# Set-up of a fused attention block reordered: weights folded first, value buffer cleared on GpSimd in two stages, maxima sent on two queues

## The chip, the cores and the metric

The kernel runs as one program on the 8 NeuronCores of a Trainium2 chip. Core c gets image c of the batch. The metric is the device time of the slowest core, in microseconds (us). A program prints one profile page for the slowest core; here that is core 7.

## What is computed

Two layers over x of shape (8, 64, 256, 256). Cut to what matters:

```python
xn  = layernorm(x over C, norm1_g, norm1_b)            # per pixel, C = 64
win = xn cut into 8x8 windows                          # 64 tokens each
q, k, v = split(win @ qkv_w + qkv_b)                   # 4 heads of 16
attn = softmax(q k^T / 4 + rel_pos_bias[rpb_table])
x1  = x + (attn v) @ proj_w + proj_b
ffn = gelu(layernorm(x1) @ ffn_w1 + ffn_b1) @ ffn_w2 + ffn_w2_b
y   = x1 + ffn + depthwise3x3(x1) + dw_b               # first layer
lf  = tanh(batchnorm(mean_hw(y) @ conv_w^T))           # 8 groups x 9 taps
out = lambda_l * ((1 + inside) * sum_k lf_k * y_shifted_k - inside * mean(y)) + (1 + lambda_h) * y
```

## The kernel before, in words

A core holds its image as two halves of 128 rows, the upper in partitions 0 to 63 (a channel each), the lower in 64 to 127. The first layer goes over 16 tiles of 8 image rows (`TILES`); a tile is four chunks (`NCH`) of 8 windows, 512 columns. The second layer runs after all tiles, since it needs the mean of y. Each engine has its instruction stream written out by hand in its own function, and nothing reorders them; they meet at semaphores (`S[...]`). A wait holds back all that stands behind it in the same stream. On VectorE each preparation goes through `chain`, which adds one to `dve_chain` and waits for it.

**Preparations.** The SP queue loads the packs `shapes`, `channels`, tile 0 of x, `hidden`, `heads` (8 small DMAs), `groups`, `bn`, then tile 1 of x. The ACT queue builds the relative position bias (`load_bias_table`): 8 DMAs into `bias_strip` (L264), a wait for all, 16 DMAs from there into `bias_t` (L271). VectorE clears its buffers (L1006 to L1018, the value buffer `v` the largest), waits for all constants, prepares masks (L1020 to L1042), waits for all of `bias_t`, casts it, and scales the weights by the gains of the layer norms (`gain_w` L1048, `gain_1` L1049). TensorE then folds the means and biases into the weights (L445 to L459). VectorE copies the folded weights out, prepares the constants of the second layer, and signals `ready` (L1076). TensorE, ScalarE and GpSimd wait for `ready` before anything else.

**Tile 0.** TensorE subtracts the channel mean (`norm_centre`, L480), ScalarE squares (L830), TensorE averages (`norm_stats`, L488), VectorE turns the result and adds epsilon (`variance`, L1088, L1089), GpSimd takes the power -0.5 (`power`, L405) and splits the result in three bf16 parts (L413 to L421), VectorE turns these (`turn_rstd`, L1095), TensorE spreads them (`norm_spread`, L496), and VectorE multiplies x by them (`apply1`, L1102). Then, for each chunk, `project_qk` (L524) and `project_v` (L537) on TensorE, `take_qk` (L839, L843) and `take_v` (L849) on ScalarE. A `guard` (L553, L559) is a first, cheap bf16 product of q and k plus bias, from which `row_max` (L1110) on VectorE takes the largest score of each row. There are 8 guards a tile and two maxima after each. Then:

```python
            max_turn(0)          # TensorE turns the maxima (L571), copy_max (L855) on ScalarE copies them
            scores(0, 0)         # waits for max_in: 8 DMAs of bring_max (L311) on the SP queue
```

**Rounds.** `rounds(T)` is the attention of tile T in four steps of 8 windows (`OCTS`): `scores` (L585, L589, L598), `Exp` on ScalarE (L900), `values` (L619), `normalise` on VectorE (L1228 to L1235), `project` (L634), `residual` (L1122). The layer norm of the next tile runs beside it. For tile 0 this is, on TensorE: centre of tile 1 (four chunks), scores 1, values 0, `norm_stats`, scores 2, values 1, `spread(0, 1, 2, 3)`, project 0, scores 3, values 2, and so on; on VectorE: `normalise(0)`, `variance`, `turn_first`, four `apply1`, `normalise(1)`. From tile 1 on, the order is another one, and the change does not touch it.

Of the kernel before, what the change touches and what calls it, by code (L numbers as in the profile page):

```python
# [12 lines left out]
C = 64  # L13
WS = 8
# [91 lines left out]
def bass_window_block(nc, a, out):  # L106
    with ExitStack() as ctx:
# [121 lines left out]
        names = """const_loaded strip_loaded bias_loaded prep_mm prep_ev dve_chain dve_prep bn_root bn_var flush_chain pool_prep ready  # L229
# [28 lines left out]
        def load_bias_table(q):  # L258


            tab = a["rpb_t"]
            for mc in range(WS):
                c0 = WS - 1 - mc
                q.dma_start(bias_strip[mc:mc + 1, :, :], tab[:, c0:c0 + WS].rearrange("(o r) c -> o r c", o=1)  # L264
                            ).then_inc(S["strip_loaded"], 16)
            q.wait_ge(S["strip_loaded"], 16 * WS)
            strip = bias_strip[:].rearrange("m (h r) c -> m h (r c)", h=NH)
            for half in range(2):
                for mr in range(WS):
                    r0, p0 = WS - 1 - mr, 64 * half + WS * mr  # L270
                    q.dma_start(bias_t[p0:p0 + WS, :, :], strip[:, :, WS * r0:WS * r0 + 64]).then_inc(  # L271
                        S["bias_loaded"], 16)

        @block.sync
        def _(sp):
# [7 lines left out]
            for name in PACKS:  # L283
                if name == "heads":
                    for i in range(8):
                        h2, s, hp = i // 4, i // 2 % 2, i % 2
                        r0 = 64 * h2 + 32 * hp + 16 * s
                        ld(packs[name][16 * i:16 * i + 16, :], a[name][r0:r0 + 16, :])
                else:
                    ld(packs[name][:], a[name])  # L290
                if name == "channels":
                    load_x(0)
            ld(bn[:, 0:4], a["bn"])

# [8 lines left out]
            def bring_max(g):  # L303
# [3 lines left out]
                for b in range(4):  # L307
                    cross, hp = b // 2, b % 2
                    for s in range(2):
# [4 lines left out]
            load_x(1)  # L314
# [76 lines left out]
        def _(pool):  # L391
# [47 lines left out]
        def _(pe):  # L439
            mm = nc.tensor.matmul  # L440

            pe.wait_ge(S["dve_prep"], 1)
            M = ps[:, 7, :]
            for s, h in halves():
                mm(ps[h, 0, 0:3 * C], centre[h, 64 * s:64 * s + 64], gain_w[h, :], start=True, stop=True)  # L445
                mm(ps[h, 1, 0:HID], centre[h, 64 * s:64 * s + 64], gain_1[h, :], start=True, stop=True)
                for k in range(3):
                    mm(ps[h, 2, k:k + 1], raw_w[h, 64 * k:64 * k + 64], cols[h, B1N:B1N + 1], start=True, stop=True)
            for k in range(HC):
                mm(ps[:, 3, k:k + 1], raw_1[0:64, 128 * k:128 * k + 128], cols[0:64, B2N:B2N + 1],  # L450
                   start=True, stop=True)
            for hp in range(2):
                last = nc.tensor.transpose(ps[:, 4, 64 * hp:64 * hp + 64],
                                           bias_t[0:64, 2 * hp:2 * hp + 2, :].rearrange("p h n -> p (h n)"),
                                           ident[0:64, 0:64])
            last.then_inc(S["prep_mm"], 1)
            pe.wait_ge(S["prep_ev"], 1)
            for s, h in halves():
                last = mm(ps[h, 2, 0:1], raw_p[h, :], vecs[h, 2:3], start=True, stop=True)  # L459
            last.then_inc(S["prep_mm"], 1)  # L460
            pe.wait_ge(S["ready"], 1)
# [111 lines left out]
            def scores(T, o):  # L573


                if o == 0:
                    pe.wait_ge(S["max_in"], 8 * 16 * (T + 1))
# [26 lines left out]
            def rounds(T):  # L604
# [37 lines left out]
                if T == 0:  # L642
                    pe.wait_ge(S["x_loaded"], 2 * 16)
                    pe.wait_ge(S["q_ready"], 8)
                    pe.wait_ge(S["v_ready"], 4)
                    norm_centre("mean1", 1, 0, lambda k: x_chunk(1, k))
                    norm_centre("mean1", 1, 1, lambda k: x_chunk(1, k))
# [166 lines left out]
        def _(act):  # L814
            actf = nc.scalar.activation
            load_bias_table(act)
# [3 lines left out]

            act.wait_ge(S["ready"], 1)
# [40 lines left out]

            for k in range(NCH):
                take_qk(0, k)
                take_v(0, k)
            residual_input(0)
            copy_max(0)
# [639 lines left out]
```

## Time and profile before

| | us |
|---|---|
| median of 3 runs | 1290.44 (1290.29 to 1290.45) |
| the profiled execution, its own time | 1290.28 |
| its span on core 7, the slowest | 1288.5 |
| spans of the 8 cores | 1282.4 to 1288.5 |

| engine | busy us | share of the span |
|---|---|---|
| PE | 1104.3 | 86% |
| DVE | 997.0 | 77% |
| ACT | 788.7 | 61% |
| POOL | 266.0 | 21% |

PE is TensorE's matmuls, PEld its weight loads, DVE VectorE, ACT ScalarE, POOL GpSimd, SP the sync engine; SPq and ACTq are the DMA issues on those two queues. Times count from the first instruction of the core. Shares over the whole span say little of a stage: here the digits of the page's 40 slices (32 us each) show PE at 1, 4 and 6 tenths in the first three and at 9 from the fifth on.

### The profile page before, as it was taken

Reading aid. Unit: us, or ns where it says so; the run is one execution under the profiler, and the core shown is the slowest. Engines: PE = TensorE matmul, PEld = TensorE weight load, DVE = VectorE, ACT = ScalarE, POOL = GpSimd, SP = SyncE. Lnnn points to the kernel's source line nnn. Section 1 sums busy time; section 2 is a strip of 40 time slices with the busy share of each in tenths; the row PEclk is TensorE's granted clock in tenths of the full one; section 3 lists DMA queues with packets and bytes.
Section 4 is the critical chain, followed back from the end, with each engine's and each line's share of the span. In section 5 each row is a group of like instructions: output and inputs, shape, how many; then the busy total and the mean of one; then the engine's idle time right before and its main releaser. Section 6 shows DMA issues by size and latency. Waiting matters only on the chain.

```text
span 1288.5 us, 38471 instructions; the slowest of 8 cores (1282.4 to 1288.5 us)
## 1 busy us (share of the span) xinstructions
PE 1104.3 (86%) x16954; PEld 535.2 (42%) x16954; DVE 997.0 (77%) x1447; ACT 788.7 (61%) x1218; POOL 266.0 (21%) x135
## 2 busy tenths in 40 slices
PE   1467999999999999999999999999999999449873
PEld 0134353535353535353535454545444445113321
DVE  5235688888888888888888888888888888686642
ACT  0143757676767676767676767676666666327664
POOL 0202132313131313131313131313131310100000
PEclk9988999999999999999999999999999999679987
DMA  4000101010001000000000000000001000469896
GB/s 91 1 3 2 37 3 35 31 35 36 35 36 35 36 34 36 35 36 34 36 34 36 34 36 34 37 34 36 35 35 35 29 9 36 100 149 204 272 271 153
DMA packets 47753, 72.06 MB, mean 56 GB/s; under 512 B 8924, under 2 KB 43364, under 8 KB 43620
## 3 DMA queue, kind: packets, MB, share of 16 engines
q1 hardware_dynamic: 43900, 52.67, 15.0%
q10 hardware_dynamic: 3688, 16.93, 3.3%
q8 instruction: 135, 2.21, 0.7%
q14 instruction: 30, 0.25, 0.1%
HBM read 34.84 MB, written 33.62 MB: 53 GB/s over the span
## 4 chain that ended last, share of the span: by engine, by line
PE 65%; DVE 16%; SPq 6%; issue 4%; DMA 2%; ACT 2%; ACTq 1%; POOL 1%; DVEq 0%; POOLq 0%
PE ps L619 10%; PE ps L707 9%; PE ps L694 9%; PE ps L598 6%; PE ps L585 5%; SPq L366 4%; PE ps L634 4%; DVE mx L1110 4%; PE ps L553 4%; PE ps L524 4%; PE ps L480 3%; PE ps L537 3%; DVE f L1128 3%; PE ps L559 3%; PE ps L496 3%
## 5 line engine op out<-in xcount | busy, mean ns | idle before, releaser
L405 POOL TENSOR_TENSOR rstd<-var,half_neg 128x32 f32<-128x32 f32 x32 | 202.2, 6318 | 806.9 <-DVE var L1089 806.9
L900 ACT ACTIVATE rows_in<-ps 128x512 f32<-128x512 f32 x256 | 132.2, 602 | 123.8 <-PE ps L598 123.6
L949 ACT ACTIVATE rows_in<-ps,hidden 128x512 f32<-128x512 f32 x256 | 156.0, 688 | 72.5 <-PE ps L694 72.4
L1110 DVE TENSOR_REDUCE mx<-ps 128x8 bf16<-128x512 f32 x256 | 162.7, 683 | 45.9 <-PE ps L559 45.9
L1128 DVE SCALAR_TENSOR_TENSOR f<-x,channels,f 128x1024 f32<-128x1024 f32 x128 | 163.0, 1281 | 10.2 <-ACT f L923 4.9
L1128 DVE SCALAR_TENSOR_TENSOR rows_in<-rows_in,channels 128x1024 f32<-128x1024 f32 x128 | 164.0, 1281 | 6.7 <-DVE rows_in L1128 0.5
L694 PE MATMUL ps<-z,w 64*128 64x512 f32 x512 | 135.3, 640 | 9.7 <-DVE z L1179 8.8
L839 ACT ACTIVATE rows_in<-ps,vecs,qmask 128x512 f32<-128x512 f32 x128 | 99.6, 778 | 70.8 <-PE ps L524 70.0
L619 PEld LDWEIGHTS ps<-rows_in,v 128*64 128x64 f32 x4096 | 124.6, 138 | 22.3 <-issue 22.3
L619 PE MATMUL ps<-rows_in,v 128*64 128x64 f32 x4096 | 133.5, 223 | 0.4 <-DVE z L1228 0.4
L1228 DVE STREAM_TRANSPOSE z<-ps 128x1024 f32<-128x1024 f32 x64 | 79.9, 1248 | 60.9 <-PE ps L619 60.7
L707 PE MATMUL ps<-rows_in,hidden 128*64 128x512 f32 x512 | 123.8, 605 | 0.0
L830 ACT ACTIVATE rows_out<-ps 128x512 f32<-128x512 f32 x128 | 69.7, 604 | 74.3 <-PE ps L480 74.3
L808 PE MATMUL ps<-rows_in,v 64*64 64x512 f32 x768 | 92.0, 636 | 18.8 <-DVE rows_out L1436 13.2
L849 ACT ACTIVATE v<-ps 64x512 f32<-64x512 f32 x128 | 75.6, 591 | 39.1 <-PE ps L537 38.4
L553 PE MATMUL ps<-bias_g,ident_bf 128*128 128x512 bf16 x256 | 83.1, 385 | 6.6 <-DVE mx L1110 1.7
L634 PE MATMUL ps<-o_sb,heads 128*128 128x512 f32 x128 | 73.4, 656 | 16.3 <-DVE x L1122 9.0
L694 PEld LDWEIGHTS ps<-z,w 64*128 64x128 f32 x512 | 44.5, 191 | 91.4 <-issue 50.6
L496 PE MATMUL ps<-rstd_rows,pick_row 128*128 128x512 bf16 x128 | 41.0, 400 | 47.0 <-DVE rstd_rows L1095 29.3
L1436 DVE SCALAR_TENSOR_TENSOR rows_out<-ps,by_c,rows_out 128x512 f32<-128x512 f32 x64 | 46.4, 747 | 42.8 <-ACT rows_out L990 16.9
L598 PE MATMUL ps<-rows_in 32*64 32x128 f32 x4096 | 78.0, 280 | 0.0
L537 PEld LDWEIGHTS ps<-w_v,rows_out 64*64 64x64 f32 x2048 | 65.7, 136 | 26.3 <-issue 23.1
(193 smaller groups left out, 1522.1 us busy)
## 6 DMA issues: line engine op xcount, KB each, us to landing
rows_out<-in_x SPq DMA_DIRECT2D x16, 1024.0 KB, 5.5
out<-rows_out SPq DMA_DIRECT2D x56, 192.0 KB
rows_in<-y_scratch SPq DMA_DIRECT2D x10, 1024.0 KB, 9.6
y_scratch<-f ACTq DMA_DIRECT2D x8, 1024.0 KB, 4.3
y_scratch<-rows_in ACTq DMA_DIRECT2D x7, 1024.0 KB, 4.5
rows_in<-y_scratch SPq DMA_DIRECT2D x3, 896.0 KB, 15.6
rows_in<-y_scratch SPq DMA_DIRECT2D x3, 768.0 KB, 17.0
max_rows<-mx_t SPq DMA_DIRECT2D x128, 4.0 KB, 1.7
```

Of the source, the lines that this page charges most:

```text
L405: return tt(rstd[:], var[:], half_neg[:], ALU.pow).then_inc(S[signal], 1)
L537: last = mm(ps[h, v_banks[k], 64 * w8:64 * w8 + 64], z1[h, 8 * k + w8, :], w_v[h, :], start=True, stop=True)
L553: mm(ps[:, bank + s, :], ident_bf[:], bias_g[:, hp:hp + 1, :].broadcast_to([128, 8, 64]), start=True, stop=False, skip_group_check=True)
L598: last = mm(ps[(upper, lower)[s ^ cross], s_bank + 2 * cross + hp, 128 * w4:128 * w4 + 128], k2[rows, w, :], q2[rows, w, :, :].rearrange(" ...
L619: last = mm(ps[64 * h2:64 * h2 + 64, o_bank + hp, 64 * w8:64 * w8 + 64], v[:, 8 * o + w8, 2 * h2 + hp, :, :].rearrange("p s e -> p (s e)") ...
L634: mm(ps[:, proj_bank, :], w_p, o_sb[:, o % 2, :], start=True, stop=True).then_inc(S["proj_mm"], 1)
L694: mm(ps[:, f_banks[j], :], w_1[h, 128 * hc:128 * hc + 128], z2[h, BANK * k:BANK * k + BANK], start=True, stop=True).then_inc(S["f1_mm"], 1)
L707: last = mm(ps[h, k % 2, :], w_2[:, hc, :], hid[:, k % 2, j, :], start=(hc == 0), stop=(hc == HC - 1))
L900: actf(prob[:, o % 2, b, :], ps[:, s_bank + b, :], ACT.Exp).then_inc(S["exp_done"], 1)
L949: actf(hid[:, k % 2, j, :], ps[:, f_banks[j], :], ACT.Gelu, bias=b_1[:, j // 2:j // 2 + 1]).then_inc(S["gelu_done"], 1)
L1110: V.tensor_reduce(mx[:].rearrange("p (a c) -> p a c", c=32)[:, 2 * (j % 2):2 * (j % 2) + 2, c0:c0 + 4], ps[:, guard_bank(k, j // 2) + j % ...
L1128: return V.scalar_tensor_tensor(dst, src[:, t // 3:t // 3 + rows, t % 3:t % 3 + IMG], taps0[:, t:t + 1], dst, ALU.mult, ALU.add)
```

## The change

What moves, part by part:

1. **Weights first.** Packs `shapes` and `channels` have a semaphore of their own, `weights_loaded`. VectorE clears only `rstd3`, `max_rows` and `pick_max`, waits for that semaphore, and does `gain_w`, `gain_1`, `mean_all` and `mean_swap`. `fold_weights` on TensorE follows at once, without the transposes of the bias, and writes other PSUM banks (4 and 5 in place of 0 and 1).
2. **No `ready` ahead of the first layer norm.** TensorE goes from `fold_weights` to the centring of tile 0; `fold_bias` (the product with `vecs`, and the two transposes of the bias) stands behind `norm_stats(1)`; TensorE waits for `ready` ahead of the first `project_qk`, ScalarE ahead of the first `take_qk`, GpSimd not at all. The other preparations of VectorE stand behind `variance(1)` (`set_up_rest`) and behind the four `apply1` (`set_up_scores`).
3. **Value buffer.** GpSimd clears `v`: for each half the part of zeros, and after `dve_prep` the ones.
4. **Loads.** The second step of the bias table moves from the ACT to the SP queue, with 8 DMAs and then one that copies the first 64 partitions to the other 64. Tile 1 of x is issued behind it and behind the landing of tile 0, `heads` last.
5. **Chunks of tile 0.** Chunks 0 and 1 are projected ahead of the first guard, and guards run two chunks behind.
6. **Maxima.** Of the 8 DMAs 4 stand on the ACT queue and 4 on SP's.
7. **Tile 1's layer norm** is centred in part before the last guard and in part after `max_copied`, squared and averaged ahead of `scores(0, 0)`; `variance` stands ahead of `normalise(0)`; `spread` stands in two halves, around `scores` 2.

```diff
 @block.sync
-            for name in PACKS:
-                ...
-                if name == "channels":
-                    load_x(0)
+            for name in ("shapes", "channels"):
+                sp.dma_start(packs[name][:], a[name]).then_inc(S["weights_loaded"], 16)
+            load_x(0)
+            for name in ("hidden", "groups"):
+                ld(packs[name][:], a[name])
             ld(bn[:, 0:4], a["bn"])
+            load_bias_table(sp)
+            sp.wait_ge(S["x_loaded"], 16)
+            load_x(1)
+            for i in range(8):
+                ...  # heads, onto heads_loaded
-            load_x(1)
             bring_max(0)
 load_bias_table
-            for half in range(2):
-                for mr in range(WS):
+            for mr in range(WS):
                 ...
+            q.wait_ge(S["bias_loaded"], 16 * WS)
+            q.dma_start(bias_t[64:128, :, :], bias_t[0:64, :, :]).then_inc(S["bias_loaded"], 16)
 @block.gpsimd
+            for s, h in halves():
+                nc.gpsimd.memset(v[h, :, :, 1 - s, :].rearrange("p w j e -> p (w j) e"), 0.0).then_inc(S["pool_prep"], 1)
+                pool.wait_ge(S["dve_prep"], 1)
+                nc.gpsimd.memset(v[h, :, :, s, HD:2 * HD].rearrange("p w j e -> p (w j) e"), 1.0).then_inc(
+                    S["pool_prep"], 1)
+                pool.wait_ge(S["pool_prep"], 4 + 2 * s)
             pool.wait_ge(S["bn_var"], 1)
             ...
-            pool.wait_ge(S["ready"], 1)
 @block.tensor
+            fold_weights()
             pe.wait_ge(S["x_loaded"], 16)
             for pair in range(2):
                 norm_centre("mean1", 0, pair, lambda k: x_chunk(0, k))
             norm_stats(1)
+            fold_bias()
             for k in range(NCH):
                 norm_spread("scale1", 0, k)
-            for k in range(NCH):
+            pe.wait_ge(S["ready"], 1)
+            for k in range(2):
                 project_qk(0, k)
                 project_v(0, k)
-                if k:
-                    guard(0, k - 1, 0)
-                    guard(0, k - 1, 1)
+            for k in range(2, NCH):
+                project_qk(0, k)
+                guard(0, k - 2, 0)
+                project_v(0, k)
+                guard(0, k - 2, 1)
+            guard(0, 2, 0)
+            guard(0, 2, 1)
             guard(0, NCH - 1, 0)
+            pe.wait_ge(S["x_loaded"], 2 * 16)
+            pe.wait_ge(S["q_ready"], 8)
+            norm_centre("mean1", 1, 0, lambda k: x_chunk(1, k))
             guard(0, NCH - 1, 1)
             max_turn(0)
+            pe.wait_ge(S["max_copied"], 1)
+            norm_centre("mean1", 1, 1, lambda k: x_chunk(1, k))
+            norm_stats(first_norm(1))
             scores(0, 0)
 rounds(0), tensor
                 else:
+                    pe.wait_ge(S["pool_prep"], 6)
+                    pe.wait_ge(S["heads_loaded"], 16 * 8)
                     values(0)
-                    norm_stats(first_norm(1))
+                    spread(0, 1)
                     scores(T, 2)
+                    spread(2, 3)
                     values(1)
-                    spread(0, 1, 2, 3)
 @block.scalar
+            for k in range(2):
+                square("mean1", 1, k)
+            copy_max(0)
+            act.wait_ge(S["max_copied"], 1)
+            for b in range(4):
+                ...
+                act.dma_start(max_rows[32 * b + 1:32 * b + 2, :]..., mx_t[p0:p0 + 16, :]).then_inc(S["max_in"], 16)
+            for k in range(2, NCH):
+                square("mean1", 1, k)
             residual_input(0)
-            copy_max(0)
 @block.vector
             variance(1)
+            set_up_rest()
             dve.wait_ge(S["rstd_ready"], 1)
             turn_rstd(1, 0)
             for k in range(NCH):
                 apply1(0, k)
+            set_up_scores()
             ... row_max x16
+            variance(first_norm(1))
```

The place that moves most is VectorE's stream ahead of the folding of the weights. Before, these are its last rows ahead of `dve_prep` (the signal behind `gain`, on which TensorE's first matmul waits); 27 rows stand ahead of them:

```order
L1041 TENSOR_TENSOR qmask<-shapes 128x2 [waits dve_chain]
L1042 COPY l1c<-channels 128x3 [waits dve_chain]
L1045 CAST bias_s<-bias_t 128x256 [waits bias_loaded,dve_chain]
L1046 TENSOR_TENSOR rows_out<-bias_t,bias_s 128x256 [waits dve_chain]
L1047 TENSOR_SCALAR bias_s<-rows_out 64x256 [waits dve_chain]
L1048 TENSOR_SCALAR gain_w<-channels 128x192 [waits dve_chain]
L1049 TENSOR_SCALAR gain<-channels 128x256 [waits dve_chain]
```

And this is the whole stream ahead of the same signal now (behind the second `mean_swap`), with the rows that follow it:

```order
L1046 MEMSET rstd 128x256
L1047 MEMSET max_rows 128x1024
L1048 MEMSET pick_max 128x64
L1050 TENSOR_SCALAR gain_w<-channels 128x192 [waits weights_loaded,dve_chain]
L1051 TENSOR_SCALAR gain<-channels 128x256
L1052 TENSOR_SCALAR mean_all<-shapes 128x128
L1054 COPY mean_swap<-mean_all 128x16 [waits dve_chain]
L1055 COPY mean_swap<-mean_all 128x16 [waits dve_chain]
L1056 CAST ident_bf<-shapes 128x128
L1057 TENSOR_REDUCE var<-shapes 128x8 [waits dve_chain]
L1060 CAST pick_row<-var 128x512 [waits dve_chain]
```

The wait for the bias table is gone from ahead of the signal, and the clears with it.

The second place is TensorE between the scores 0 and the projection of tile 0 (`max_in` is the landing of the maxima, `squared` ScalarE's squares). Before:

```order
L585 MATMUL ps<-bias_s,twice 128x512 [waits max_in]
L598 MATMUL ps<-rows_in 64x128 x32
L480 MATMUL ps<-rows_out,shapes 64x512 [waits squared,v_ready,q_ready,x_loaded]
L585 MATMUL ps<-bias_s,twice 128x512 [waits exp_done] x4
L619 MATMUL ps<-rows_in,v 64x64 [waits squared,exp_done]
L488 MATMUL ps<-rows_out,mean_all 32x512 [waits squared]
L585 MATMUL ps<-bias_s,twice 128x512 [waits exp_done] x4
```

Now:

```order
L498 MATMUL ps<-rows_out,shapes 64x512 [waits ln_read,max_copied]
L506 MATMUL ps<-rows_out,mean_all 32x512 [waits squared]
L605 MATMUL ps<-bias_s,twice 128x512 [waits max_in,dve_prep]
L618 MATMUL ps<-rows_in 64x128 x32
L605 MATMUL ps<-bias_s,twice 128x512 [waits exp_done] x4
L639 MATMUL ps<-rows_in,v 64x64 [waits exp_done,squared,heads_loaded,pool_prep]
L514 MATMUL ps<-rstd_rows,pick_row 128x512 [waits squared,rstd_rows_in] x2
L605 MATMUL ps<-bias_s,twice 128x512 [waits exp_done] x4
```

The centring and the averages of tile 1 stand ahead of the first scores, and the first spreads behind the first values.

## Rows read from the trace of the kernel before

**Rows 1.** Windows: length, busy us of PE, PEld, DVE, ACT, POOL, PEclk, DMA share, GB/s
```profile
0.00:40.00 40.00, 5.89 (x34) 4.53 (x38) 22.55 (x55) 0.00 (x0) 0.95 (x7) 1.00 0.34 73
...
88.00:93.00 5.00, 4.56 (x76) 2.41 (x80) 0.00 (x0) 0.08 (x1) 0.00 (x0) 0.50 0.00 0
```
**Rows 2.** Chain of waits from 0 to 60 us: start, length, what
```profile
8.14 5.38 DMA bias_strip<-in_rpb_t
...
24.78 1.95 DMA bias_t<-bias_strip
...
27.94 0.33 DVE gain_w L1048
...
33.67 0.33 PE ps L453 x2
...
39.76 2.06 PE ps L480 x8
41.83 1.28 ACT L830
```
**Rows 3.** Timeline of DVE, clears: start, length, line, tile, idle before
```profile
4.41 6.88 DVE L1010 MEMSET v<- 128x8192 f32 x1 [1.77 <-issue]
...
11.78 1.76 DVE L1012 MEMSET v<- 64x2048 f32 x1 [0.48 <-DVE v L1010]
```
**Rows 4.** Windows of 1 us in which the weights move, columns as in rows 1
```profile
2.00:3.00 1.00, 0.00 (x0) 0.00 (x0) 0.49 (x3) 0.00 (x0) 0.00 (x0) 1.00 0.94 262
3.00:4.00 1.00, 0.00 (x0) 0.00 (x0) 0.00 (x0) 0.00 (x0) 0.00 (x0) 1.00 1.71 291
```
**Rows 5.** DMA issues of the first 5 us: KB, us from issue to landing
```profile
rows_out<-in_x SPq DMA_DIRECT2D x1, 1024.0 KB, 8.7
channels<-in_channels SPq DMA_DIRECT2D x1, 303.0 KB
shapes<-in_shapes SPq DMA_DIRECT2D x1, 195.0 KB
```
**Rows 6.** GpSimd by line: duration ns min/median/max (memset, copy, power)
```profile
L394 POOL MEMSET zero<- x1: 124/124/124, 0.8 to 0.8; 128x32 f32 x1
...
L434 POOL COPY rows_in<-rows_in x8: 213/213/644, 1160.6 to 1244.4; 128x16 f32<-128x16 f32 x8
...
L405 POOL TENSOR_TENSOR rstd<-var,half_neg x32: 5437/6409/6412, 48.3 to 1107.5; 128x32 f32<-128x32 f32 x32
```
**Rows 7.** Timeline of GpSimd: start and first instructions, and a split step
```profile
0.24 0.10 POOL L1498 MEMSET const-float32-0.0<- 128x1 f32 x1 [0.24 <-issue]
...
53.85 0.25 POOL L413 TENSOR_TENSOR rstd<-rstd,zero 128x32 bf16<-128x32 f32 x1
```
**Rows 8.** Timelines at 160 us, a power beside DVE
```profile
160.28 6.40 POOL L405 TENSOR_TENSOR rstd<-var,half_neg 128x32 f32<-128x32 f32 x1 [15.98 <-DVE var L1089]
...
160.12 2.67 DVE L1128 SCALAR_TENSOR_TENSOR rows_in<-rows_in,channels 128x1024 f32<-128x1024 f32 x2
```
**Rows 9.** Chain of waits from 78 to 122 us
```profile
82.30 0.65 SPq L311
...
86.67 1.72 DMA max_rows<-mx_t
...
88.44 1.89 PE ps L585 x4
...
97.46 2.04 PE ps L619 x64
...
111.43 0.62 PE ps L496
...
119.27 2.02 PE ps L619 x64
```
**Rows 10.** Timeline of DVE in the chunks of tile 0
```profile
69.04 1.29 DVE L1110 TENSOR_REDUCE mx<-ps 128x8 bf16<-128x512 f32 x2 [0.83 <-PE ps L559]
...
76.80 4.88 DVE L1110 TENSOR_REDUCE mx<-ps 128x8 bf16<-128x512 f32 x8 [1.54 <-PE ps L559]
```

More of the change, by code:

```diff
@@ L308, in bring_max @@
                     cross, hp = b // 2, b % 2
-                    for s in range(2):
+                    for s in range(2 if g else 1):
                         p0 = 64 * (s ^ cross) + 32 * cross + 16 * hp
@@ L440, in _ @@
             mm = nc.tensor.matmul
[L442 to L461, printed above, removed]
+            def fold_weights():
+                pe.wait_ge(S["dve_prep"], 1)
+                for s, h in halves():
+                    mm(ps[h, 4, 0:3 * C], centre[h, 64 * s:64 * s + 64], gain_w[h, :], start=True, stop=True)
+                    mm(ps[h, 5, 0:HID], centre[h, 64 * s:64 * s + 64], gain_1[h, :], start=True, stop=True)
+                    for k in range(3):
+                        mm(ps[h, 2, k:k + 1], raw_w[h, 64 * k:64 * k + 64], cols[h, B1N:B1N + 1], start=True, stop=True)
+                for k in range(HC):
+                    last = mm(ps[:, 3, k:k + 1], raw_1[0:64, 128 * k:128 * k + 128], cols[0:64, B2N:B2N + 1],
+                              start=True, stop=True)
+                last.then_inc(S["prep_mm"], 1)
@@ new lines, in fold_bias @@
+            def fold_bias():
+                pe.wait_ge(S["prep_ev"], 1)
+                for s, h in halves():
+                    mm(ps[h, 2, 0:1], raw_p[h, :], vecs[h, 2:3], start=True, stop=True)
+                pe.wait_ge(S["bias_loaded"], 16 * WS)
+                for hp in range(2):
+                    last = nc.tensor.transpose(ps[:, 3, 64 * hp:64 * hp + 64],
+                                               bias_t[0:64, 2 * hp:2 * hp + 2, :].rearrange("p h n -> p (h n)"),
+                                               ident[0:64, 0:64])
+                last.then_inc(S["prep_mm"], 1)
@@ L576, in scores @@
                 if o == 0:
+                    if T == 0:
+                        pe.wait_ge(S["dve_prep"], 2)
                     pe.wait_ge(S["max_in"], 8 * 16 * (T + 1))
@@ L900, in _ @@
                         actf(prob[:, o % 2, b, :], ps[:, s_bank + b, :], ACT.Exp).then_inc(S["exp_done"], 1)
-                    if T == 0 and o == 0:
-                        for k in range(NCH):
-                            square("mean1", 1, k)
                     if T and o == 1:
@@ L1033, in _ @@
-            picked = var[:, 0:2]
-            for s in range(2):
-                chain(V.tensor_reduce(picked[:, s:s + 1], ident[:].rearrange("p (b r) -> p b r", r=32)[:, :, s], AX.X, ALU.add))
-                chain(V.tensor_scalar(pick_max[:, 64 * s:64 * s + 64], picked[:, s:s + 1].broadcast_to([128, 64]),
-                                      MAX_UNIT, None, ALU.mult))
-            chain(V.tensor_copy(mean_swap[:, 0:16], mean_all[:, 64:80]))
-            chain(V.tensor_copy(mean_swap[:, 16:32], mean_all[:, 48:64]))
@@ L1048, in _ @@
-            chain(V.tensor_scalar(gain_w[:], raw_w[:], cols[:, G1:G1 + 1], None, ALU.mult))
-            V.tensor_scalar(gain_1[:], raw_1[:], cols[:, G2:G2 + 1], None, ALU.mult).then_inc(S["dve_prep"], 1)
+            dve.wait_ge(S["const_loaded"], n_const[0])
+            V.tensor_scalar(bn[:, 6:7], bn[:, 3:4], BN_EPS, None, ALU.add).then_inc(S["bn_var"], 1)
             dve.wait_ge(S["prep_mm"], 1)
-            chain(V.tensor_copy(w_qk[:], ps[:, 0, 0:128]))
-            chain(V.tensor_copy(w_v[:].rearrange("p (b a d) -> p b a d", b=2, a=2),
-                                ps[:, 0, 128:192].rearrange("p (a b d) -> p b a d", a=2, b=2)))
@@ new lines, in set_up_scores @@
+            def set_up_scores():
+                chain(V.memset(f_of(0)[:, 0, :], 0.0))
+                chain(V.memset(edge_above[:], 0.0))
+                chain(V.memset(x_last[:].rearrange("p a b -> p (a b)"), 0.0))
+                dve.wait_ge(S["bias_loaded"], 16 * (WS + 1))
+                rest = z2[:, 0:256].rearrange("p (h n) -> p h n", h=NH)
+                chain(V.tensor_copy(bias_s[:], bias_t[:]))
+                chain(V.tensor_tensor(rest, bias_t[:], bias_s[:], ALU.subtract))
+                V.tensor_scalar(bias_s[64:128, :, :], rest[64:128, :, :], 2.0 ** 11, None, ALU.mult).then_inc(
+                    S["dve_prep"], 1)
@@ L1275, in _ @@
                     normalise(0)
-                    variance(first_norm(1))
                     turn_first()
```

121 lines of the change are left out of this document (61 added, 60 removed).

## The prediction

> **What bounds the kernel now.** I read the page's 40 slices first. From the fifth on TensorE is busy nine tenths of the time, so in the steady state the kernel is TensorE's, and the change leaves those tiles as they are. The first three slices are thin, so the question is how long tile 0 takes to reach that state. The windows [rows 1] say how thin: in the first 40 us TensorE works 5.89 us, VectorE 22.55, ScalarE nothing. Then the chain of waits [rows 2]: the bias table's first step lands at 13.52 us (8.14 + 5.38), its second at 26.73, only then comes `gain_w` at 27.94, the fold until 34.0, the constants, and the first centring at 39.76. VectorE's timeline [rows 3] shows that the clears (6.88 + 2 x 1.76 us for the value buffer) hide under that table. After this come three more serial stretches: the layer norm of tile 0 (39.76 to 59.66, a quarter of it one 5.44 us power [rows 6]), the maxima's transfer (82.30 to 88.39) and the layer norm of tile 1 (TensorE idle until 111.43) [rows 9]. The steady state follows whatever time the first tile ends, so I count what is gained or lost up to one mark: the end of `values(2)` of tile 0, at 119.27 + 2.02 = 121.29 us.
>
> **1. Start to first centring.** Now `gain_w` needs two packs alone, 498 KB. x, issued third on the same queue, lands at 1.66 + 8.7 = 10.4 us [rows 5]. The windows move 553 KB between 2 and 4 us [rows 4], so the packs are through at about 4, and I take 5.0 for the landing (bounds 4.0 and 10.4). VectorE's three clears (0.27, 0.91, 0.11) are over at 2.3. Then 0.32 + 0.35 + 0.23 + 2 x 0.17 and gaps, 1.4 us, and `dve_prep` comes at 6.4. The fold without its transposes is 28.70 to 33.67, 5.0 us, so the centring starts at 11.5, and x is there. Before: 39.76. **-28.3** (if the packs land only with x, -22.9).
>
> **2. Layer norm of tile 0.** The table load of 1.28 us stood behind the wait for the first centring [rows 2]; with the wait for `ready` moved behind the squares, it carries no wait and falls into ScalarE's idle time at the start. **-1.3** (0 to -1.3). Squares, averages and turn otherwise last as before (5.45 - 1.3 from centring to the last square, 2.0, 1.0), so GpSimd's power may start at 18.6. Meanwhile VectorE does the 22 steps of `set_up_rest`, by their rows 5.3 us, until 24.0, and the power and its five splits take 7.2 us, until 25.9: covered by 1.9 us. If that cover were gone each further us would be on the path. `fold_bias` needs 8 bias DMAs on SP: the first step of the table lands as before at 13.5 or a bit earlier, 8 issues of 0.7 to 0.9 end at 19.7, landing at 21, transposes at 22, before VectorE asks at 23.7. A power that starts beside a VectorE step with two buffers as input has taken 6.4 instead of 5.44 us [rows 6, 8]; `set_up_rest` starts with clears, so I take **+0.3** (0 to +1.0).
>
> **3. Value buffer on GpSimd.** VectorE's 10.4 us go, but they hid under the table, so the gain is already in item 1. New: 12,288 elements per partition on GpSimd in four clears, 4,096 ahead of `dve_prep`, 8,192 behind it, and then the small power for `bn`, 0.6 us, all ahead of the power at 18.6. The trace has no long clear on GpSimd. Lower end: 1 and 32 elements took 99 and 124 ns [rows 6, 7], 0.8 ns per element. Upper end: a split of 32 elements took 252 ns against 99, 4.9 ns per element. I take 0.86, the rate of VectorE's clear of 2,048 (1.76 us), since the lower end is the only row of the same operation and both agree: the first is over at 4.5, the rest lasts from 6.5 to 13.8, 4 us of slack, cost 0. The slack is gone at 1.35 ns per element.
>
> **4. Chunks and maxima.** From the first product to the last maximum: 59.66 to 81.68. VectorE sits idle before six of the eight pairs and works the last eight maxima in one piece [rows 10]. With two chunks projected ahead, ScalarE never waits, but the guards 0 to 3 still share one pair of banks, so each waits for the maxima before (0.83 us idle, as in rows 10). Placing each step by its row I end at 80.9, the centring of tile 1 between included: **-0.8** (0 to -2). `set_up_scores` (2.5 us) is over 5 us before the first maximum.
>
> **5. Maxima's transfer.** 8 issues of 0.57 to 0.65 us and 1.72 us of landing, 6.1 us [rows 9]. Four on each queue: 2.5 to 2.8 + 1.7 = 4.4. But TensorE now centres, ScalarE squares the last two chunks only behind its own four issues (2.8 + 1.1), and the averages (1.0 to 2.0) come after: the first scores start 4.9 to 5.9 behind the copy. The late one is not the transfer but the averages. **-0.7** (+0.3 to -1.7).
>
> **6. Round of tile 0.** Count from the first scores, S (88.44 before). The scores take 4.45 at the low clock [rows 1, 9]. The 2.2 us of centring and 1.0 of averages are gone between, but scores 1 wait for four exponentials of 0.52, so `values(0)` ends at S + 10.8 (11.1 before). The power for tile 1 has run since S + 1 and is over at S + 8.2. VectorE first has `normalise(0)`, 3.1 us, then the turn, 0.7: the spread starts at S + 14.5, where before it was S + 23.0. TensorE is idle for 3.7 us there, since the spread stands ahead of scores 2. Then spread, scores 2, spread, `values(1)`, project 0, scores 3, `values(2)` (1.0, 3.0, 1.0, 2.1, 1.1, 2.6, 2.1): S + 27.4 against S + 32.9. **-5.5** (-3 to -7.5; both ends by whether the clock falls in the gap, as in rows 1, where after idle stretches it stands at 0.50, the lower of its levels 1.2 and 2.4 GHz).
>
> **Sum.** -28.3 - 1.3 + 0.3 - 0.8 - 0.7 - 5.5 = -36.3 against the profiled execution's 1290.28 us (0.16 under the median of 1290.44): **1254.0 us**. `heads` (landing near 30), tile 1 of x (near 30) and `v` (14) are needed at 45 or later, so they cost nothing. With all ends on the good side it is 1248.
>
> **Rivals.**
>
> *A. GpSimd's clears are late.* At 2.4 ns per element (0.252 us for 32 against 0.213 for 16 in rows 6 and 7) they are over at 10.8 + 19.7 = 30.5, the power starts at 31.0 in place of 18.6: +12.4, 1266.4 us. For it: GpSimd's rows are rough. Against: the pair of clears. 0.10.
>
> *B. VectorE queues behind the clears.* In rows 8 the power lasts 0.96 us longer when it meets a VectorE step that began 0.16 us earlier and lasts 1.28: one waits for the other. If this also holds the other way, each cast, copy and `tensor_scalar` of VectorE beside a clear waits for its end: at 0.86 ns `pick_row`, `l1c` and `bn` are pushed until 13.8, the rest until 16, still ahead of 17.6; at 1.2 ns `gain_w` waits 0.9 us and the last clear ends at 17.3, so the variance comes 2.5 us late: 1256.5 us. The Trainium skill (SBUF — State Buffer, section Who interferes with whom) has the rule: VectorE in its two-port modes and GpSimd exclude each other, and the first to issue holds the ports for the whole instruction. By that rule the forecast stays at up to 0.86 ns, and at 1.2 it is this rival. 0.10.
>
> *C. The packs land late.* With x at 10.4: +5.4, 1259.4 us. The windows speak against it, the shared queue for it. 0.07.
>
> *D. The round keeps its length.* If the turn behind `normalise(0)` and a clock at 0.50 eat item 6: 1259.5 us. 0.10.
>
> *E. Slower.* GpSimd clears at the upper end, 4.9 ns: over at 21.2 + 40.5 = 61.7, power at 62.3, +43.7 against -36.3: 1297.7 us. It decides from 4.35 ns on. The pair of clears speaks against it, the long fixed shares of all GpSimd rows leave it open. 0.04, a quarter of this within 0.2% of the time before.
>
> **How the numbers follow.** Forecast 0.59, A 0.10, B 0.10, C 0.07, D 0.10, E 0.04. 0.2% (2.6 us) is about what a measurement of this kernel tells from no change. Everything but E is faster by more: faster 0.96, same 0.01, slower 0.03. The range takes in the bounds of the six items and A to D: 1248 to 1267.
>
> **What would show it.** Centring's first matmul near 11.5 us and not 17 (C); GpSimd's last clear near 14 and its power near 18.6 (A, B, E); the table load ahead of 10 us; the last maximum 21.3 us after the first product; first scores 5 to 6 us after the copy, released by the averages; the spread 14.5 us after the first scores, released by VectorE's turn. It is wrong if GpSimd's clears or the `ready` signal appear in the chain of waits, or if tile 1 shows a wait that it did not have.

## The result and the profile after

The changed kernel takes **1253.42 us** (median of 4 runs, 1253.2 to 1254.29); the kernel before, beside it, 1290.45 (4 runs, 1290.29 to 1291.14). The ratio is 0.9715, its 95% interval 0.9702 to 0.9727. The profiled execution has a span of 1251.4 us on its slowest core (core 7). The forecast was 1254.0.

The page of the changed kernel: the rows of the 40 slices for TensorE and GpSimd.

```profile
PE   4889999999989999999999999999999998539872
...
POOL 5102223232323232323130405040413120200000
```

TensorE's first slices hold a 4 and two 8s, and from the fourth on stands the 9. GpSimd's first slice is a 5: the clears and the first power now stand in the same 32 us.

The windows of the changed kernel on core 7, with the columns of rows 1: the first 40 us, and the round of tile 0 in three pieces.

```profile
0.00:40.00 40.00, 23.43 (x222) 12.93 (x222) 21.57 (x61) 11.19 (x18) 18.40 (x17) 1.00 0.28 74
```
```profile
57.00:62.00 5.00, 4.27 (x77) 1.60 (x73) 0.90 (x2) 1.44 (x4) 3.46 (x1) 0.75 0.01 3
62.00:67.00 5.00, 4.65 (x135) 3.30 (x135) 0.05 (x1) 3.05 (x7) 3.25 (x6) 1.00 0.01 3
```
```profile
70.00:78.00 8.00, 7.29 (x118) 3.88 (x120) 3.22 (x6) 1.96 (x4) 0.00 (x0) 0.59 0.01 2
```

Against [rows 1] TensorE works 23.43 us in the first 40 instead of 5.89. In the round the granted clock averaged 0.75 of full speed in the first 5 us, was 1.00 in the next, and 0.59 from 70 to 78 us, behind the idle time in the middle.

The chain of waits of the changed kernel, core 7, from 0 to 85 us: start, length, what (pieces of `issue` under 0.1 us are left out).

```profile
1.20 3.10 DMA channels<-in_channels
4.39 0.32 DVE gain_w L1050
...
10.54 3.63 PE ps L498 x16
...
17.41 0.73 DVE rows_out L1133
...
29.85 1.99 PE ps L542 x16
...
53.74 0.60 ACTq L901
54.38 1.09 ACT rows_out L857 x2
55.52 1.94 PE ps L506 x8
57.46 1.82 PE ps L605 x4
...
59.74 1.15 PE ps L618 x63
...
74.00 1.94 PE ps L618 x64
...
82.22 2.02 PE ps L639 x64
```

And TensorE's timeline of the same core where it stands idle in the round: start, length, line, operation, in brackets the idle time before and its releaser.

```profile
70.71 1.04 PE L514 MATMUL ps<-rstd_rows,pick_row 128*128 128x512 bf16 x2 [3.81 <-DVE rstd_rows L1140]
```

Where the bias table stood in [rows 2], the transfer of one pack stands, 3.10 us. Neither a clear of GpSimd nor the signal `ready` is in the chain. Between copy and scores no transfer is left: four issues of ScalarE, its two squares, and the averages, as item 5 had it. The mark, the end of `values(2)` of tile 0, is at 82.22 + 2.02 = 84.24 us instead of 121.29. On core 7 that is 37.05 us earlier, and it comes apart like this (before, from [rows 2, 6, 9, 10] and the sum's own marks; after, from the chain above and the timelines; where the chain has an instruction 0.07 us late, behind the end of the one before it, as with the centring (10.47) and the first scores (57.39), the timeline's start is taken):

| stretch, core 7 | before | after | change | forecast |
|---|---|---|---|---|
| start to first centring | 39.76 | 10.47 | -29.3 | -28.3 |
| centring to GpSimd's power | 8.57 | 7.96 | -0.6 | -1.3 |
| power to first product | 11.33 | 11.42 | +0.1 | +0.3 |
| first product to last maximum | 22.02 | 21.40 | -0.6 | -0.8 |
| last maximum to first scores | 6.76 | 6.14 | -0.6 | -0.7 |
| first scores to mark | 32.85 | 26.85 | -6.0 | -5.5 |

By the medians of the 8 cores the mark comes 35.8 us earlier. Behind it little changed: the rest of the span is 1165.7 us before and 1165.0 after (medians).

GpSimd's and VectorE's timelines of the changed kernel, core 7: start, length, line, operation, in brackets the idle time before and its releaser.

```profile
0.97 3.50 POOL L404 MEMSET v<- 64x4096 f32 x1
5.59 1.81 POOL L406 MEMSET v<- 64x2048 f32 x1 [1.11 <-DVE mean_swap L1055]
5.90 1.77 DVE L1060 CAST pick_row<-var 128x512 bf16<-128x512 f32 x1
7.45 3.68 POOL L404 MEMSET v<- 64x4096 f32 x1
7.71 0.16 DVE L1063 TENSOR_TENSOR qmask<-shapes 128x2 f32<-128x2 f32 x1
7.91 3.25 DVE L1064 COPY l1c<-channels 128x3 f32<-128x3 f32 x1
7.97 1.28 ACT L857 ACT_TABLE_LOAD   x1 [7.97 <-issue]
...
11.07 1.82 POOL L406 MEMSET v<- 64x2048 f32 x1
11.19 0.15 DVE L1066 TENSOR_SCALAR bn<-bn 72x1 f32<-72x1 f32 x1
...
14.20 1.08 ACT L857 ACTIVATE rows_out<-ps 128x512 f32<-128x512 f32 x2 [0.62 <-PE ps L498]
...
18.43 5.44 POOL L417 TENSOR_TENSOR rstd<-var,half_neg 128x32 f32<-128x32 f32 x1 [4.88 <-DVE var L1134]
...
20.16 0.48 DVE L1087 TENSOR_SCALAR twice<-shapes 64x128 f16<-64x128 f32 x2
...
25.55 0.71 DVE L1140 STREAM_TRANSPOSE rstd_rows<-rstd 128x512 bf16<-128x512 bf16 x1 [1.88 <-POOL rstd L433]
```

The clears of 4,096 elements take 3.50 us (0.855 ns each) and 3.68 us, and the last clear ends at 12.89, 0.9 us before the forecast's 13.8; the power has 4.88 us of slack. VectorE is held beside them: the cast of `pick_row` lasts until 7.67, just behind the end of the clear beside it (5.59 + 1.81 = 7.40), and the copy of three elements into `l1c` until 11.16, as the next clear does (7.45 + 3.68 = 11.13). Rival B's mechanism is there, and it costs nothing, since the path next needs VectorE at 17.41.

### The profile page after: what moved, and what is told of

The parts are those of the page before. It is cut to its first block, busy times and chain, and to the rows that moved or that the text cites. A ratio compares the mean times of both kernels' runs of the same rounds, so it can differ in the third digit from the quotient of the medians.

```text
span 1251.4 us, 38470 instructions; the slowest of 8 cores (1244.8 to 1251.4 us)
## 1 busy us (share of the span) xinstructions
PE 1105.3 (88%) x16954; PEld 534.8 (43%) x16954; DVE 990.5 (79%) x1444; ACT 788.9 (63%) x1218; POOL 275.1 (22%) x139
## 4 chain that ended last, share of the span: by engine, by line
PE 67%; DVE 17%; SPq 4%; issue 4%; ACT 2%; DMA 2%; POOL 1%; ACTq 0%; DVEq 0%
PE ps L639 10%; PE ps L723 9%; PE ps L710 9%; PE ps L618 6%; PE ps L605 5%; PE ps L654 4%; DVE mx L1155 4%; PE ps L571 4%; PE ps L542 4%; SPq L373 3%; PE ps L498 3%; PE ps L555 3%; DVE f L1173 3%; PE ps L506 3%; PE ps L577 3%
## 5 line engine op out<-in xcount | busy, mean ns | idle before, releaser
L1173 DVE SCALAR_TENSOR_TENSOR f<-x,channels,f 128x1024 f32<-128x1024 f32 x128 | 163.0, 1281 | 10.5 <-ACT f L958 4.9
## 6 DMA issues: line engine op xcount, KB each, us to landing
rows_in<-y_scratch SPq DMA_DIRECT2D x10, 1024.0 KB, 10.5
```

The source lines that it names most:

```text
L1173: return V.scalar_tensor_tensor(dst, src[:, t // 3:t // 3 + rows, t % 3:t % 3 + IMG], taps0[:, t:t + 1], dst, ALU.mult, ALU.add)
```

## The experiments

Each is one edit of the changed kernel. The first four ran on a slower chip (the kernel before took 1305.03 us there), so I read the marks of the stages for all of them; each ratio is to the kernel before on the same chip. Where an edit doesn't reach the start, the first centring still differs by up to 0.5 us from run to run, and the mark with it. On the single cores the stretch to the last maximum is 21.2 to 21.4 us wherever its order is that of the changed kernel, so 0.2 us there tells nothing. Medians of the 8 cores, us:

| kernel | first centring | power starts | product to last maximum | copy to scores | scores to mark | mark | us | ratio, 95% |
|---|---|---|---|---|---|---|---|---|
| before | 39.49 | 47.42 | 22.06 | 6.23 | 32.06 | 119.70 | 1290.45 | 1 |
| changed | 10.95 | 18.38 | 21.37 | 5.56 | 26.44 | 83.94 | 1253.42 | 0.9715 (0.9702-0.9727) |
| e1_gate | 27.38 | 35.09 | 21.28 | 5.57 | 26.53 | 100.31 | 1283.28 | 0.986 (0.9793-0.9927) |
| e2_dve_clears | 21.56 | 29.51 | 21.18 | 5.56 | 26.39 | 94.31 | 1274.55 | 0.9803 (0.9748-0.9858) |
| e3_more_clears | 11.18 | 21.35 | 21.18 | 5.56 | 26.50 | 86.53 | 1266.34 | 0.9734 (0.9675-0.9793) |
| e4_round_old | 11.07 | 18.77 | 21.39 | 4.02 | 31.68 | 88.26 | 1272.82 | 0.9786 (0.9713-0.9858) |
| e5_one_behind | 11.36 | 19.08 | 22.51 | 5.56 | 26.68 | 85.78 | 1255.19 | 0.9728 (0.9711-0.9746) |
| e6_sp_only | 11.19 | 18.47 | 21.29 | 6.28 | 27.51 | 85.38 | 1255.68 | 0.9736 (0.9718-0.9753) |
| e7_turn_first | 11.07 | 18.70 | 21.18 | 5.55 | 21.35 | 78.91 | 1249.09 | 0.9681 (0.9664-0.9699) |
| e8_scores_first | 11.43 | 19.38 | 21.37 | 5.57 | 24.31 | 81.91 | 1251.8 | 0.9709 (0.9691-0.9726) |
| e9_table_late | 11.03 | 18.92 | 21.31 | 5.56 | 26.61 | 84.54 | 1253.62 | run once |

**The gate alone.** Is item 1 the wait for the bias table, or the order of the transfers? The table's wait is put back, everything else stays:

```diff
             dve.wait_ge(S["weights_loaded"], 2 * 16)
+            dve.wait_ge(S["bias_loaded"], 16 * (WS + 1))
             ready_chain(V.tensor_scalar(gain_w[:], ...))
```

> The changed kernel with one wait put back: VectorE waits for the whole bias table ahead of gain_w. Theory (the start was bound by the gate in front of the fold, not by the amount of preparation): the table's last DMA is issued at 18.86 us in the changed kernel, so it lands near 20.9 and gain_w starts there in place of 4.39. All behind it moves by 16.5 us: 1270 us, first centring near 27.0. Rival (what was won came from the clears that left VectorE, and the table is hidden by the transfer of x and the layer norm): under 3 us.

The timeline and the chain of waits of this kernel, core 4:

```profile
18.78 2.02 DMA bias_t<-bias_t
20.94 0.32 DVE gain_w L1051
```

`gain_w` came at 21.30 (median) and the mark moved by +16.4, against +16.5 expected. So of the 28.5 us (medians) that the first centring came earlier, 16.4 are the wait. The remaining 12.1 are read from the two traces and not run one by one: the table's earlier landing gives 6.4 (`gain_w` at 21.3 instead of 27.7, medians) and the shorter way from `gain_w` to the centring the rest (6.1 us instead of 11.8).

**The clears back on VectorE.** Here they are no longer hidden under the table:

```diff
+            chain(V.memset(v[:].rearrange("p w j s e -> p (w j s e)"), 0.0))
+            for s, h in halves():
+                chain(V.memset(v[h, :, :, s, HD:2 * HD]..., 1.0))
             dve.wait_ge(S["weights_loaded"], 2 * 16)
```

GpSimd's four clears and TensorE's wait for them are taken out.

> The changed kernel with the value buffer cleared by VectorE again, ahead of gain_w. Theory: the clears (6.88 + 2 x 1.76 us and their gaps) are no longer covered by the bias table, so gain_w starts near 13.8 in place of 4.39: +9.4, 1263 us; pick_row and l1c are back at 0.43 and 0.17 us. Rival (the clears were free before and stay free, since x lands at 10 us and the fold can wait): +3 at most, 1256 us.

VectorE's timeline, core 5:

```profile
4.06 6.88 DVE L1042 MEMSET v<- 128x8192 f32 x1 [1.77 <-issue]
...
15.48 0.32 DVE L1046 TENSOR_SCALAR gain_w<-channels 128x192 f32<-128x192 f32 x1
...
16.99 0.43 DVE L1056 CAST pick_row<-var 128x512 bf16<-128x512 f32 x1
...
17.65 0.17 DVE L1060 COPY l1c<-channels 128x3 f32<-128x3 f32 x1
```

`gain_w` came at 15.5, not 13.8: I had left out the 1.77 us ahead of the long clear, which stand in [rows 3] too. The mark moved by +10.4 (expected +9.4). `pick_row` is back at 0.43 us and `l1c` at 0.17, so it is the clears beside them that hold them. With the clears left on VectorE the change would still have gained, but 10.4 us less.

**More clears on GpSimd.** Two further clears of 4,096 elements ahead of the power, to use up the slack:

```diff
                 pool.wait_ge(S["pool_prep"], 4 + 2 * s)
+            for s, h in halves():
+                nc.gpsimd.memset(v[h, :, :, 1 - s, :]..., 0.0).then_inc(S["pool_prep"], 1)
+            pool.wait_ge(S["pool_prep"], 8)
```

TensorE's wait for the clears counts the two more.

> The changed kernel with two further clears of 4096 elements on GpSimd (the zeros written once more), 7.2 us. Theory: the clears end at 12.9 and the small power at 13.5, 4.9 us ahead of the large one at 18.4, so 7.2 us more overrun the slack by 2.4: power near 20.8, 1255.8 us; VectorE's steps that read SBUF for a cast, copy or tensor_scalar beside the clears stretch to the clear's end. Rival (VectorE's held steps cost too, as the variance's tensor_scalar waits for a clear and the small power comes after that): +3 to +5.

GpSimd's and VectorE's timelines, core 7:

```profile
13.36 7.07 POOL L410 MEMSET v<- 64x4096 f32 x2
```
```profile
13.47 3.43 DVE L1080 TENSOR_SCALAR vecs<-qmask,vecs 128x2 f32<-128x2 f32 x1
16.95 0.72 DVE L1136 STREAM_TRANSPOSE rows_out<-ps 128x512 f32<-128x512 f32 x1
17.70 2.77 DVE L1137 TENSOR_SCALAR var<-rows_out 128x32 f32<-128x32 f32 x1
```

7.1 us more of clears move the power by 3.0 (median) and the mark by 2.6, expected 2.4: some 4 us vanish in the slack. The variance, 32 elements that took 0.19 us without the clears, is held for 2.77 until the clear ends, but the transpose between is not. Slack counted on GpSimd alone still gives the right sum, because the power waits for the clears anyway.

**The round as it was.** The averages of tile 1, its variance and its spreads go back to the places of the kernel before:

```diff
             norm_centre("mean1", 1, 1, lambda k: x_chunk(1, k))
-            norm_stats(first_norm(1))
             scores(0, 0)
...
                     values(0)
-                    spread(0, 1)
+                    norm_stats(first_norm(1))
                     scores(T, 2)
-                    spread(2, 3)
                     values(1)
+                    spread(0, 1, 2, 3)
```

VectorE's `variance` moves behind `normalise(0)` accordingly.

> The changed kernel with the old order in the first round: averages behind values 0, variance behind normalise 0, all four spreads behind values 1. The centring of tile 1 stays ahead of the scores. Theory: the first scores come 1.1 us earlier (4.4 us behind the copy, when the maxima land), and the round takes 31.3 us from them to the end of values 2 in place of 26.8, by the power that VectorE releases only behind normalise 0: +3.4, 1256.8 us. Rival (the idle time in the round is spent either way and only the place moves): within 1 us.

The chain of waits, core 7:

```profile
70.62 5.45 POOL rstd L417
```

The transfer over two queues takes 4.02 us from copy to scores when nothing else stands between (4.4 expected), and the round takes 31.68 instead of 26.44. The mark is 4.3 later, where I had expected 3.4. The power's 5.45 us stand in the chain again; the changed order's gain is that they run beside the scores.

**Guards one chunk behind.**

```diff
-            for k in range(2):
-                project_qk(0, k)
-                project_v(0, k)
-            for k in range(2, NCH):
+            for k in range(NCH):
                 project_qk(0, k)
-                guard(0, k - 2, 0)
                 project_v(0, k)
-                guard(0, k - 2, 1)
+                if k:
+                    guard(0, k - 1, 0)
+                    guard(0, k - 1, 1)
```

> The changed kernel with the guards of tile 0 one chunk behind the projections, as before. Theory (the maxima bound the chunks either way, as guards 0 to 3 share a pair of banks; two chunks ahead save ScalarE's and VectorE's waits alone): from the first product to the last maximum 22.0 us in place of 21.4, the mark at the end of values 2 of tile 0 0.6 us later. Rival (the chunks ahead save nothing): 21.4 again; or they save a projection per chunk, 2 us.

VectorE's maxima in the changed kernel (first block) and in this one (second), core 7:

```profile
42.64 1.29 DVE L1155 TENSOR_REDUCE mx<-ps 128x8 bf16<-128x512 f32 x2 [0.82 <-PE ps L577]
44.75 4.87 DVE L1155 TENSOR_REDUCE mx<-ps 128x8 bf16<-128x512 f32 x8 [0.83 <-PE ps L577]
```
```profile
45.23 1.29 DVE L1151 TENSOR_REDUCE mx<-ps 128x8 bf16<-128x512 f32 x2 [0.82 <-PE ps L577]
48.05 3.68 DVE L1151 TENSOR_REDUCE mx<-ps 128x8 bf16<-128x512 f32 x6 [1.53 <-PE ps L577]
52.06 1.29 DVE L1151 TENSOR_REDUCE mx<-ps 128x8 bf16<-128x512 f32 x2 [0.33 <-PE ps L577]
```

The stretch is 22.51 against 21.37, so two chunks ahead are worth 1.1 us, nearly twice what I expected; every second pair of maxima waits 1.53 us instead of 0.82 when the next chunk's products stand ahead of its guards. The intervals of the two kernels' ratios overlap, so the stretch tells this and the total does not.

**Maxima on one queue.** SP issues all eight, ScalarE none:

```diff
-                    for s in range(2 if g else 1):
+                    for s in range(2):
...
-            act.wait_ge(S["max_copied"], 1)
-            for b in range(4):
...
-                act.dma_start(max_rows[32 * b + 1:32 * b + 2, :]..., mx_t[p0:p0 + 16, :]).then_inc(...)
```

> The changed kernel with all 8 DMAs of the maxima on the SP queue. Theory (the two queues bring the landing to 4.0 us behind the copy, but the averages hold the first scores until 5.5): first scores 6.1 us behind the copy, 0.6 later, released by the DMA; the mark 0.6 later. Rival (the queues share what issues cost, and two queues give nothing): no change.

Chain of waits and windows of this kernel, core 7:

```profile
55.79 1.73 DMA max_rows<-mx_t
...
57.66 1.86 PE ps L605 x4
```
```profile
57.00:62.00 5.00, 4.34 (x72) 2.15 (x72) 0.00 (x0) 0.00 (x0) 5.00 (x1) 0.50 0.02 4
62.00:67.00 5.00, 4.24 (x76) 2.04 (x76) 0.00 (x0) 2.07 (x4) 1.44 (x6) 0.55 0.00 0
```

Copy to scores is 6.28, +0.7, as expected. The round is 1.1 longer as well, which I had not: on core 7 TensorE stood idle for 2.00 us ahead of the scores, where it works through the averages in the changed kernel, and the granted clock was 0.50 and 0.55 in these two windows against 0.75 and 1.00. The cores of this kernel run the same order and differ in the clock. Windows of core 5, whose first scores start at 58.96 us:

```profile
59.00:64.00 5.00, 4.31 (x72) 2.08 (x72) 0.00 (x0) 0.58 (x2) 4.92 (x2) 0.54 0.01 3
64.00:69.00 5.00, 4.63 (x128) 3.13 (x130) 0.00 (x0) 3.05 (x8) 1.21 (x5) 1.00 0.01 3
```

On cores 0, 2 and 5 the granted clock rose to 1.00 at 4.4 to 4.6 us behind the first scores, and the round took 26.6 to 26.7 us, as in the changed kernel. On the other five it rose only after 8.4 to 9.7 us, and the round took 27.5 to 27.9. So the longer round goes with the clock and not with the order of the work; what made the clock rise late on five cores is not shown. The mark is 1.4 later. The two queues are worth 0.7 us by themselves, and the late clock costs about 1.1 more.

**VectorE turns first.** The middle of the round is the one place where TensorE is idle for long (3.81 us). Here the turn of tile 1's factors goes ahead of `normalise(0)`, and TensorE does `values(1)` ahead of the second spreads:

```diff
-                    normalise(0)
                     turn_first()
+                    normalise(0)
...
                     scores(T, 2)
-                    spread(2, 3)
                     values(1)
+                    spread(2, 3)
```

> The changed kernel with two swaps in the first round: VectorE turns the rstd of tile 1 ahead of normalise 0, and TensorE does values 1 ahead of spread 2 and 3. Theory (in the changed kernel the power is over at 65.6 and TensorE waits from 66.9 to 70.7 for a turn that stands behind 3.1 us of normalise): spread at 67.0, project 0 near 74.1 in place of 78.8, the mark 4.5 us earlier, 1249 us. Rival (VectorE's own work after values 0, 3.1 us of normalise and 2.6 of apply, bounds project 0): 2 us or less.

The chain of waits and a window, core 7:

```profile
65.59 2.01 PE ps L639 x64
67.60 0.54 PE ps L514 x2
```
```profile
67.00:78.00 11.00, 10.34 (x268) 6.81 (x264) 8.96 (x13) 3.62 (x8) 0.00 (x0) 1.00 0.01 4
```

The gap is gone and the clock stays at 1.00 through the stretch that stood at 0.59. The round takes 21.35 us, 5.1 less, the mark comes 5.0 earlier, and the kernel takes **1249.09 us**. The interval of its ratio lies wholly under that of the changed kernel: this version is faster than both, though by the intervals narrowly (0.9699 against 0.9702); the marks say it more clearly. VectorE's swap was not run without TensorE's.

**Scores first.** The same gap filled from TensorE's side alone:

```diff
                     values(0)
-                    spread(0, 1)
                     scores(T, 2)
+                    spread(0, 1)
                     spread(2, 3)
                     values(1)
```

> The changed kernel with scores 2 ahead of spread 0 and 1, VectorE's order untouched. Theory (the 3.8 us gap of TensorE takes the 2.4 to 3.6 us of scores 2, and the clock does not fall in it): mark 3 us earlier, 1250.5 us. Rival (the gap is only moved, since the second spreads wait for the products with the first): 1 us or less.

TensorE's timeline, core 7:

```profile
71.87 0.60 PE L514 MATMUL ps<-rstd_rows,pick_row 128*128 128x512 bf16 x2 [1.38 <-DVE rstd_rows L1140]
...
74.03 3.37 PE L639 MATMUL ps<-rows_in,v 128*64 128x64 f32 x64
```

The round is 24.31, 2.1 shorter, the kernel 1251.8 us. It lies between my theory (-3) and the rival: 1.38 us of the gap remain, the second spreads wait for VectorE's products with the first (0.66 and 0.22 us), and `values(1)` runs at a lower clock, 3.37 us against 2.08. That is core 7. On cores 0, 1 and 4 the clock stayed at 1.00 through the gap, and the round took 23.3 to 23.7 us, 2.7 to 3.2 less than the changed kernel's 26.44, as I had expected; on the other five it was 0.50 for 3.4 us, and the round took 24.2 to 24.6.

**The table load behind the wait.** A wait instruction goes back ahead of ScalarE's first square, where the kernel before had the wait for `ready`; this one is for `dve_prep`, which is long there by then:

```diff
+            act.wait_ge(S["dve_prep"], 1)
             for k in range(NCH):
                 square("mean1", 0, k)
```

> The changed kernel with one more wait ahead of ScalarE's first square (on dve_prep, which is long there), so that the table load stands behind the first centring again. The prediction gave the table load's 1.28 us to the path; the profile after shows 4.8 us from the first centring to the last square against 5.5 before, as the last two squares wait for TensorE. Theory (two of the four squares run beside TensorE's second pair, so only the last wait counts): the last square ends 5.4 us after the first centring, 0.65 later than in the changed kernel, and the power 0.65 later. Rival (the whole 1.28 us is on the path): 6.1 us.

ScalarE's timeline, core 6:

```profile
13.15 1.28 ACT L857 ACT_TABLE_LOAD   x1 [13.15 <-PE ps L498]
```

The load stands behind the first centring again, and from centring to the last square it is 5.43 us, as before the change (5.43), against 4.81: the early load gives 0.62 us, not its 1.28. This kernel was run once, 1253.62 us.

## Why the prediction held, and where it did not

The total is 0.6 us from the forecast, inside the range, and on the side that had 0.96. Some of that is luck: on core 7, from which the sum was made, the start came 1.0 us better than forecast, the table load 0.7 worse, the round 0.5 better. By the medians of the 8 cores the start gained 28.5 us and the round 5.6, so what was better than forecast is mostly core 7's own: after the change its first centring (10.47) is the earliest of the eight (the latest is 12.81), and before the change its round (32.85) was the second longest. On six of the eight cores that round took 31.6 to 32.2 us, and the granted clock rose to 1.00 there 3.3 to 4.1 us behind the first scores, on core 7 after 5.0.

- **Item 1, -28.3: measured -29.3.** The mechanism is shown by e1_gate (16.4 of the 16.5 us expected) and e2_dve_clears. The packs landed 3.1 us after their issue, at 4.30 on core 7, not at 5.0 (`gain_w`, which waits for them, starts at 4.39 to 6.72 on the eight cores); x, issued behind them, did not hold them back (rival C is out). The first centring was at 10.5, not 11.5.
- **Item 2, table load -1.3: measured -0.6.** This is the mis-sized term. I took the load's whole length, but the last two squares wait for TensorE's second pair of chunks (0.62 us idle in the timeline above), so that once the load is gone TensorE ends the stretch. e9_table_late gives 0.62.
- **Item 2, power +0.3: measured 0.** The power took 5.44 us beside `set_up_rest`, which starts with clears. Between power and first product 0.1 us was lost in all. VectorE's wait ahead of its turn was 1.88 us, the forecast 1.9: this cover hides `set_up_rest` (23 steps, where the prediction counted 22) and the bias table.
- **Item 3, 0: measured 0.** 0.855 to 0.90 ns per element against 0.86 taken; e3_more_clears confirms the size of the slack. A and E are out. B's mechanism is real in part: a clear of GpSimd held a cast, a copy and two `tensor_scalar`s of VectorE about until its end, the last two in e3_more_clears. The trace agrees with the Trainium skill (SBUF — State Buffer, section Who interferes with whom) in this, and also in that the `tensor_tensor` with two inputs in SBUF (`qmask`, 0.16 us) was not held, since a clear only writes. But `bn`, a `tensor_scalar` of one element, which B had pushed until 13.8, ran in 0.15 us at 11.19 beside a clear. And beside the power, though GpSimd had issued first, no such exclusion shows: the two `tensor_scalar`s of `twice` took 0.48 us (before, with no GpSimd work beside them, 0.48). At the rate measured B has no price on the path.
- **Item 4, -0.8: measured -0.6** (-0.7 by medians). e5_one_behind puts 1.1 us on the two chunks ahead, but that kernel, with the guards as they were before the change, is 0.4 to 0.5 longer than before (22.51 against 22.06), so something else in the stretch costs that. The centring of tile 1 now stands between the last guards, and the last two maxima wait 0.33 us for the guard behind it, which they did not before; it was not run by itself. The prediction also misread [rows 10]: VectorE sits idle before five of the eight pairs, not six.
- **Item 5, -0.7: measured -0.6.** The scores started behind the averages, 5.54 us after the copy. e4_round_old shows the transfer alone at 4.02 and e6_sp_only the single queue at 6.28.
- **Item 6, -5.5: measured -6.0** (-5.6 by medians). The size is near, but two of its parts missed in opposite senses. Scores 0 took 3.5 us and not the 4.45 of the low clock, as the clock averaged 0.75 there and not 0.50, with TensorE coming from the averages straight into them; `values(0)` ended 9.5 us after the first scores, not 10.8, and the spread came at 13.3, not 14.5. Against that, scores 2 ended 4.4 us after their start behind the gap (71.54 to 75.94), at a granted clock that averaged 0.59, where I had counted 3.0. The idle time was 3.81 us, 3.7 expected, released by VectorE's turn. D is out.

## What to carry over

A wait that gates a whole preparation is worth its distance to the next thing that would gate it: here the table's wait gave 16.4 us alone, and 10.4 of the gain rested on moving work that had been free under it. The two do not add up, since either alone holds `gain_w` back (to 21.3 and to 15.5); both together were not run. Whoever removes such a cover must look at everything that hid beneath. Where an idle stretch of TensorE remains, ask first which engine's own order makes it: one swap on VectorE with one on TensorE (5.0 us) gave more than twice what a reordering on TensorE alone gave (2.0), and kept the granted clock at 1.00. And a removed step gives its length only if nothing beside it ends later.

## What the runs showed of the hardware

- GpSimd clears float32 at 0.855 to 0.90 ns per element (3.50 and 3.68 us for 64 x 4,096), a strided 2,048 in 1.81 us, as fast as VectorE's clear (1.76 us).
- Beside a GpSimd clear, VectorE's cast of 512 elements took 1.77 us instead of 0.43, a copy of 3 elements 3.25 instead of 0.17, a `tensor_scalar` of 32 elements 2.77 instead of 0.19; its transpose out of PSUM (0.72), its `tensor_tensor` (0.16) and a `tensor_scalar` of one element (0.15) were not held. Beside GpSimd's power of 5.44 us, two `tensor_scalar`s of 128 elements took their usual 0.48 us.
- The granted clock was low behind idle time of TensorE, so that it cost more than its length: behind 2.00 us idle right ahead of the scores the granted clock (0.50 is 1.2 GHz, 1.00 is 2.4) averaged 0.50 and 0.55 in the next 10 us (e6_sp_only, core 7), and behind 3.81 us in the middle of the round 0.59 in 8 us; where the gap was gone it was 1.00 (e7_turn_first). Cores of one kernel differ in when the clock rises: in e6_sp_only at 4.4 to 4.6 or at 8.4 to 9.7 us behind the first scores, which made 0.8 to 1.2 us of the round.
- VectorE started its long clear 1.77 us after the one before with nothing that the profile shows to wait for, on all cores, in the kernel before and in e2_dve_clears. What this is stays open.
